# A prologue with the statistics of six tiles on ScalarE, another order of loads, values made in place, and two of four masks added by GpSimd

**Profile.** How to read it: one execution, slowest core, us unless ns; L and a number is a source line. 1 busy time by engine, 2 the same in 40 slices (tenths; PEclk the granted TensorE clock), 3 DMA queues, 4 the chain that set the end, 5 groups by cost and what they waited for, 6 DMA issues and landing times.

```text
span 203.5 us, 2413 instructions
## 1 busy us (share of the span) xinstructions
PE 142.2 (70%) x811; PEld 82.9 (41%) x811; DVE 157.9 (78%) x264; ACT 69.8 (34%) x96; POOL 133.4 (66%) x165
## 2 busy tenths in 40 slices
PE   0000002645467949799999999999999999999900
PEld 0000002544123434446646646656556566455500
DVE  2499999899957956998898898898997684773551
ACT  2202307885427163323623433343222214021000
POOL 2515633889459877789898889889898436244440
PEclk9999999965555999999999999999999999999995
DMA  6999995003992992101302302203203131133033
GB/s 226 333 384 394 387 388 167 0 0 54 140 202 43 143 196 51 39 13 54 105 30 73 106 16 89 89 17 103 65 38 108 52 103 52 55 103 103 14 141 103
DMA packets 11529, 24.31 MB, mean 119 GB/s; under 512 B 795, under 2 KB 1051, under 8 KB 11518
## 3 DMA queue, kind: packets, MB, share of 16 engines
q1 hardware_dynamic: 8126, 15.79, 21.4%
q0 software_dynamic: 3392, 8.39, 19.8%
HBM read 19.98 MB, written 4.19 MB: 119 GB/s over the span
## 4 chain that ended last, share of the span: by engine, by line
PE 51%; DMA 22%; DVE 10%; POOL 8%; SPq 5%; issue 2%; ACT 1%; DVEq 0%; POOLq 0%
PE scores L852 14%; PE scores L853 14%; PE scores L854 14%; DMA x_sb<-in_mask_Bx1xS_ff 13%; DMA ctx_sb<-in_ctx 7%; PE prod L839 5%; PE trans L845 3%; SPq L267 3%; POOL qw L326 2%; POOL val L332 2%; DMA z<-in_L_ffn_vector_pool,pool_row 2%; DVE idx L801 1%; POOL wlo L312 1%; PE trans L833 1%; SPq L275 1%
## 5 line engine op out<-in xcount | busy, mean ns | idle before, releaser
L852 PE MATMUL scores<-whi,z2lo 128*128 128x512 f16 (+1 forms) x192 | 65.6, 341 | 2.0 <-DVE z2lo L608 2.0
L853 PE MATMUL scores<-wlo,z2hi 128*128 128x512 f16 (+1 forms) x192 | 65.5, 341 | 0.0
L854 PE MATMUL scores<-whi,z2hi 128*128 128x512 f16 (+1 forms) x192 | 65.4, 340 | 0.0
L411 POOL DMA_INDIRECT z<-in_L_ffn_vector_pool,pool_row x16 | 18.9, 1182 | 26.9 <-DVE pool_row L803 22.4
L608 DVE SCALAR_TENSOR_TENSOR z2lo<-trans,z2hi 128x512 f16<-128x512 f32 x16 | 11.0, 689 | 22.0 <-ACT z2hi L475 22.0
L466 ACT COPY qxT<-trans 128x512 bf16<-128x512 bf16 x16 | 9.4, 585 | 51.2 <-PE trans L833 51.2
L852 PEld LDWEIGHTS scores<-whi,z2lo 128*128 128x128 f16 x192 | 18.7, 98 | 17.2 <-DVE z2lo L608 3.0
L854 PEld LDWEIGHTS scores<-whi,z2hi 128*128 128x128 f16 x192 | 18.7, 97 | 15.5 <-issue 0.3
L853 PEld LDWEIGHTS scores<-wlo,z2hi 128*128 128x128 f16 x192 | 18.8, 98 | 13.6 <-issue 0.2
L867 PE MATMUL prod<-ident,spread 128*128 128x128 f32 x2 | 0.9, 462 | 33.4 <-DVE spread L630 33.4
L801 DVE FIND_INDEX8 idx<-top,sums 128x8 uint32<-128x1251 f32 x16 | 23.3, 1454 | 0.0
(11 more groups left out here) (80 smaller groups left out, 234.4 us busy)
## 6 DMA issues: line engine op xcount, KB each, us to landing
ctx_sb<-in_ctx SPq DMA_DIRECT2D x4, 1024.0 KB, 13.7
x_sb<-in_mask_Bx1xS_ff POOLq DMA_DIRECT2D x4, 1024.0 KB, 11.6
out<-x_sb SPq DMA_DIRECT2D x15, 256.0 KB, 2.0
x_sb<-in_x SPq DMA_DIRECT2D x3, 1024.0 KB, 14.8
gate_sb<-in_L_ffn_gate_w SPq DMA_DIRECT2D x1, 1280.0 KB, 15.5
x_sb<-in_x SPq DMA_DIRECT2D x2, 512.0 KB, 3.7
gate_sb<-in_L_ffn_gate_w SPq DMA_DIRECT2D x1, 1024.0 KB, 14.8
gb<-in_L_ffn_gate_b SPq DMA_DIRECT2D x1, 625.5 KB, 11.8
```

What stands on the lines that cost most here:

```text
L411: pool.indirect_dma_start(out=z2[:, j, :], out_offset=None, in_=pool_rows, in_offset=bass.IndirectOffsetOnAxis(ap=pool_row[:, j:j + 1], ax ...
L852: pe.matmul(dst, z2lo[:, par, k, :], whi[:, k, lo:hi], start=k == 0, stop=False)
L853: pe.matmul(dst, z2hi[:, par, k, :], wlo[:, k, lo:hi], start=False, stop=False)
L854: last = pe.matmul(dst, z2hi[:, par, k, :], whi[:, k, lo:hi], start=False, stop=k == KT - 1)
```

**Old kernel.**

| what | value |
|---|---|
| median of 3 runs | 206.47 us (206.4 to 206.51) |
| the profiled execution's own time | 205.33 us |
| its span in the trace | 203.5 us |
| busy TensorE, VectorE, GpSimd, ScalarE | 142.2, 157.9, 133.4, 69.8 us |
| first scoring matmul starts | 64.99 us |
| the multiply of the powers on VectorE (line 573) at 47.26 (128x512), at 53.51 (128x1024) | 4.10, 0.43 us |
| TensorE busy in 91 to 190 us | 98.53 of 99 us |
| granted TensorE clock in 0 to 31, 45 to 66, 66 to 190 us | 1.00, 0.50, 1.00 |
| share of the chain that ended last: mask transfers | 13% |

**Reference program.**

```python
def _layernorm(x, axis=-1, eps=1e-05):
    m = jnp.mean(x, axis=axis, keepdims=True)
    v = jnp.var(x, axis=axis, keepdims=True)
    return (x - m) / jnp.sqrt(v + eps)

def _fp8_quant_dequant(x):
    amax = jnp.max(jnp.abs(x))                    # one maximum over the whole tensor
    scale = 448.0 / jnp.maximum(amax, 1e-12)
    q = jnp.clip(x * scale, -448.0, 448.0).astype(jnp.float8_e4m3fn)
    return q.astype(jnp.float32) / scale

def _L0_xattn_ref(input, weight, bias):
    return jnp.einsum('bmk,bkn->bmn', _fp8_quant_dequant(input), _fp8_quant_dequant(weight)) + bias

def _L0_ffn_ref(x, gate_w, gate_b, vector_pool):  # gate_w 1251 x 512, vector_pool 1250 x 33 x 512
    scores = jnp.einsum('bsh,vh->bsv', x, gate_w) + gate_b
    max_idx = jnp.argmax(scores, axis=-1)
    safe_idx = jnp.minimum(max_idx, num_vector - 1)
    replacement = vector_pool[safe_idx, 16]
    return jnp.where((max_idx == num_vector)[..., None], x, replacement)

# x, ctx: 4 x 512 x 512 f32; mask: 4 x 1 x 512
x = x + _L0_xattn_ref(_layernorm(x), ctx_2048, mask_Bx1xS2_ff0)
x = x + _L0_ffn_ref(_layernorm(x), gate_w, gate_b, vector_pool)
```

**Patch.** Statistics of tiles 4 to 9 are made on ScalarE (two passes a tile: mean, then the sum of squares about it). The loads are issued in another order, with x ahead of the gate weights and the masks of batches 0 and 1 loaded, broadcast over the partitions, into a buffer of their own. GpSimd adds those two masks by tile with tensor operations; the masks of batches 2 and 3 are still added by an accumulating transfer, and VectorE waits for each batch's mask where its first tile needs it. The scaled values are written over z and over ctx instead of into a ring of two buffers, and the powers have a ring of four. The units of quantisation hold tiles of one kind. The gate's scale comes from its sum of squares by integer shifts instead of a square root and a reciprocal. One leading gate slice instead of two is copied for GpSimd. The order of the prologue's pieces changes on every engine.

```diff
...
     NC = len(COLS)
-    assert TB == KT == TC == 4 and NT == 16
+    MS = 4
+    X_PIECES = ((0, 2), (2, 4), (4, 8), (8, 12), (12, 14), (14, 16))
...
-        FIRST_UNITS = [(("w", 0), ("w", 1)), (("w", 2), ("w", 3)), (("x", 0),), (("x", 1), ("x", 2)),
-                       (("x", 3), ("w", 4)), (("x", 4), ("w", 5)), (("w", 6), ("w", 7))]
-        NFIRST = len(FIRST_UNITS)
-        LAST_FIRST = NFIRST - 1
-        X0_UNIT = 2
-        LAST_STEP = NT - 7
-        def unit_of(n):
...
+        UNITS = [("w", 0, 2), ("w", 2, 2), ("x", 0, 1), ("x", 1, 2), ("x", 3, 1), ("w", 4, 2), ("w", 6, 2), ("x", 4, 2),
+                 ("w", 8, 2), ("x", 6, 2), ("w", 10, 2), ("x", 8, 2), ("x", 10, 2),
+                 ("w", 12, 2), ("x", 12, 2), ("w", 14, 2), ("x", 14, 2)]
+        NFIRST = 8
+        X0_UNIT, X1_UNIT = 2, 3
+        DVE_SHIFTS = [{1: 1, 2: 1, 4: 1, 6: 0, 0: 0}.get(u, 1) for u in range(len(UNITS))]
+        POOL_SHIFTS = [n - d for (_, _, n), d in zip(UNITS, DVE_SHIFTS)]
...
-        POOL_Z = (2, 3, 6, 7, 8, 9, 10, 11, 12, 13)
-        POOL_GATES = 2
+        POOL_Z = (2, 3, 6, 7, 10, 11, 15)
+        ACT_STATS = (4, 5, 6, 7, 8, 9)
+        POOL_GATES = 1
         LAST_PIECES = ((0, D // 2), (D // 2, D))
-        GATE_PIECES = ((0, GF // 2), (GF // 2, GF))
...
-            for t, loaded in ((0, x_in_first), (TC // 2, x_in[0])):
-                sp.dma_start(x_sb[:, t:t + TC // 2, :], x_rows[:, t:t + TC // 2, :]).then_inc(loaded, 16)
+            load_x(0)
+            load_x(1)
             load_ctx(0)
-            for c in range(1, NCH - 1):
-                load_x(c)
-                load_ctx(c)
+            load_x(2)
+            sp.dma_start(mask_sb[:, :, :], mask[0:MASK_ROWS, :, :].rearrange("b o s -> o b s").to_broadcast(
+                [P, MASK_ROWS, D])).then_inc(mask_loaded, 16)
+            load_ctx(1)
+            load_ctx(2)
+            load_x(3)
+            load_ctx(3)
+            load_x(4)
+            load_x(5)
             load_gate(0)
-            load_ctx(NCH - 1)
-            load_x(NCH - 1)
             load_gate(1)
-            sp.dma_start(gate_sb[0:GR, GF, :], gate_w[GF * P:G, :]).then_inc(gate_loaded[2], 16)
+            sp.wait_ge(tail_zeroed, 1)
+            load_gate(2)
             sp.dma_start(gb[:, :], gate_b.rearrange("(o g) -> o g", o=1).to_broadcast([P, G])).then_inc(gb_loaded, 16)
...
+            def source(u, lo, hi):
+                kind, t, _ = UNITS[u]
+                return (ctx_sb if kind == "w" else z_sb)[:, t + lo:t + hi, :]
+            def shift(u):
+                lo, hi = DVE_SHIFTS[u], UNITS[u][2]
+                pool.wait_ge(magic_done, u + 1)
+                pool.tensor_tensor(source(u, lo, hi), source(u, lo, hi), magic[:, u % MS, lo:hi, :],
+                                   ALU.add).then_inc(shifted_pool, 1)
...
+            def quantise(u, lo=0, hi=None):
...
+                kind, t, n = UNITS[u]
...
+                pool.tensor_tensor(dst, source(u, lo, hi), magic[:, u % MS, lo:hi, :], ALU.subtract).then_inc(quant_pool, 1)
+            def add_mask_row(t):
+                pool.tensor_tensor(x_sb[:, t, :], x_sb[:, t, :], mask_sb[:, t // TB, :], ALU.add).then_inc(xm_done, 1)
...
             def add_mask(b):
-                if b == 0:
-                    pool.wait_ge(st_done, NT)
-                    pool.wait_ge(z_done, NT - len(POOL_Z))
-                    pool.wait_ge(z_pool_done, len(POOL_Z))
                 pool.dma_start(x_sb[:, b * TB:(b + 1) * TB, :],
                                mask[b:b + 1, 0:1, :].to_broadcast([P, TB, D]), accum_op=ALU.add).then_inc(masked[b], 16)
...
+            def add_epsilon(lo, hi):
+                if lo in ACT_STATS:
+                    pool.wait_ge(squares_done, sum(t < hi for t in ACT_STATS))
+                    pool.tensor_scalar(small[:, 0, lo:hi], squares[:, lo:hi], 1.0 / D, LN_EPS, ALU.mult, ALU.add).then_inc(var_eps, 1)
+                else:
+                    pool.wait_ge(mv_done, sum(t not in ACT_STATS for t in range(hi)))
+                    pool.tensor_scalar(small[:, 0, lo:hi], mv[:, lo:hi, 1], LN_EPS, 1.0, ALU.add, ALU.mult).then_inc(var_eps, 1)
+                    pool.tensor_scalar(small[:, 1, lo:hi], mv[:, lo:hi, 0], -1.0, 0.0, ALU.mult, ALU.add).then_inc(mean_negated, 1)
...
             pool.wait_ge(power_set, 1)
-            for t in POOL_Z:
-                if t % TC in (0, 2):
-                    if t == NT - TC:
-                        shift(0, slice(0, 1), w0_shifted)
-                    if t % TC == 0 or t < 2 * TC:
-                        coefficients(t // TC)
-                        pool.wait_ge(coef_done, t // TC + 1)
-                pool.tensor_scalar(z_sb[:, t, :], x_sb[:, t, :], small[:, 2, t:t + 1], small[:, 3, t:t + 1],
-                                   ALU.mult, ALU.add).then_inc(z_pool_done, 1)
-            shift(0, slice(1, 2), shift_done)
-            pool.wait_ge(w0_shifted, 1)
-            quantise_first(0)
-            shift(1, slice(1, 2), shift_done)
-            pool.wait_ge(w2_shifted, 1)
-            quantise_first(1)
-            add_mask(0)
+            add_epsilon(0, 4)
+            coefficients(0, 1, 1)
+            layernorm(0)
+            pool.wait_ge(mask_loaded, 16)
+            normalised(0)
+            for t in range(TB):
+                add_mask_row(t)
+            add_epsilon(4, 8)
+            pool.wait_ge(means_done, 4)
+            coefficients(1, 2, 1)
+            layernorm(1)
+            normalised(1)
+            add_mask_row(4)
+            add_mask_row(5)
+            add_epsilon(8, 10)
+            add_epsilon(10, 12)
+            pool.wait_ge(means_done, 6)
+            coefficients(2, 4, 2)
+            layernorm(2)
+            add_mask_row(6)
+            add_mask_row(7)
+            add_epsilon(12, 16)
+            coefficients(3, 5, 3)
+            layernorm(3)
+            shift(0)
+            quantise(0)
+            shift(1)
+            quantise(1)
             gate_rest(0)
-            add_mask(1)
-            quantise_first(3)
+            quantise(X1_UNIT, 0, 1)
+            shift(X1_UNIT)
             coefficients2(0, 0)
-            gate_rest(1)
+            quantise(X1_UNIT, 1, 2)
+            normalised(3)
+            quantise(4)
+            shift(5)
+            quantise(5)
             add_mask(2)
+            coefficients2(1, 1)
+            shift(6)
+            quantise(6)
             add_mask(3)
-            def shift_w4():
-                shift(4, slice(1, 2), w4_shifted)
-                pool.wait_ge(w4_shifted, 1)
-            quantise(FIRST_UNITS[4], 4, 0, 3, shift_w4)
-            coefficients2(1, 1)
-            pool.wait_ge(qx_T, 1)
-            quantise_first(5)
-            shift(LAST_FIRST, slice(0, 2), w_shifted)
+            pool.wait_ge(qx_T, 2)
+            shift(7)
+            quantise(7)
             coefficients2(2, 0)
-            quantise_first(LAST_FIRST)
...
-                    if len(unit) == 2:
-                        pool.wait_ge(magic_done, n + NFIRST + 1)
-                        pool.tensor_tensor(val[:, (j + NFIRST) % 2, 1, :], val[:, (j + NFIRST) % 2, 1, :],
-                                           magic[:, (j + NFIRST) % 2, 1, :], ALU.add).then_inc(shift_pool_done, 1)
+                u = n + NFIRST
+                if u < len(UNITS):
+                    pool.wait_ge(shifted_dve, dve_shifts(u))
+                    shift(u)
                 if ahead(n, 3):
                     coefficients2(n + 3, (j + 3) % 2)
-                if unit:
-                    pool.wait_ge(qx_T, n + 2 + (n >= LAST_STEP - 1))
-                    quantise(unit, n + NFIRST, (j + NFIRST) % 2, (j + 5 + (n == LAST_STEP)) % 4,
-                             step=n if len(unit) == 2 else None)
+                if u < len(UNITS):
+                    kind, t, _ = UNITS[u]
+                    if kind == "x":
+                        pool.wait_ge(qx_T, t - 2)
+                    quantise(u)
...
+            def values(kind, t, n):
+                src, s, done = (ctx_sb, 1, wval_done) if kind == "w" else (z_sb, 0, xval_done)
+                act.activation(src[:, t:t + n, :], src[:, t:t + n, :], ACT.Copy, scale=qscale[:, s:s + 1]).then_inc(done, n)
...
+            def statistics(lo, hi, piece):
+                act.wait_ge(x_in[piece], 16)
+                for t in range(lo, hi):
+                    act.activation(qw[:, TB + ACT_STATS.index(t), :], x_sb[:, t, :], ACT.Copy, scale=-1.0 / D,
+                                   accum_out=small[:, 1, t:t + 1]).then_inc(means_done, 1)
+                for t in range(lo, hi):
+                    act.wait_ge(means_done, sum(u <= t for u in ACT_STATS))
+                    act.activation(qw[:, TB + len(ACT_STATS) + ACT_STATS.index(t), :], x_sb[:, t, :], ACT.Square, bias=small[:, 1, t:t + 1],
+                                   accum_out=squares[:, t:t + 1]).then_inc(squares_done, 1)
...
+            layernorm(0)
+            statistics(4, 8, 2)
```

(233 more changed lines are left out.)

212 lines of the change are left out of this document (95 added, 117 removed).

**Effect.** Slower: a run takes 3.1% more time than it did.

| | before | after |
|---|---|---|
| median | 206.44 us (205.38 to 206.51, 4 runs) | 212.41 us (211.18 to 213.03, 4 runs) |
| ratio to before | | 1.0311 (95% interval 1.0264 to 1.0358) |
| the profiled execution: time, span | 205.33, 203.5 us | 212.74, 210.9 us |
| first scoring matmul starts | 64.99 us | 67.59 us |
| transposes of normalised tile 1, 2, 3 start | 73.96, 81.89, 91.48 us | 79.71, 91.02, 98.91 us |

The kernel became slower by 3.1%: the medians differ by 5.97 us, the two profiled executions by 7.41. In the profiles the transposes of tile 3 are 7.43 us later and the span is 7.4 us longer: the whole loss is made ahead of them. It is largest at tile 2, whose transposes are 9.13 us later; behind them the kernel before had a gap on TensorE, up to 86.05 us, that is gone now.

A forecast was written before the change was run, and what follows sets the result against it. TensorE, nearly always busy from about 65 us, was taken to bound the kernel by its scoring start and early idling; about 7 us earlier, not all arriving, gave a net 4.5 to 5 us: 201.5 us, range 197.5 to 205.5.

The forecast's parts named there:

- The start of tile 0's scaling at about 41 us: VectorE, prologue: with six tiles' statistics (3.9 us) on ScalarE and x loaded some 2 us earlier, scaling starts about 41, not 45.21.
- About 4 us back between that scaling and the product of tile 0: VectorE: without GpSimd's mask transfer beside it the 4.10 us multiply returns about 3 us; the 1.16 us mask 0 wait goes.
- The first scoring about 7 us earlier, near 58: TensorE: the earlier scaling, faster multiply and missing mask wait together start the first scoring about 7 us earlier, near 58.
- Passes of GpSimd ahead of the coefficients of tiles 1 and 2: GpSimd: quantisations of 1.13 us a tile come first, so tile 1's transposes come about 68, tile 2's about 79 us.
- The last masks' wait of 1.93 us gone, then the old pace: Each batch waits for its own mask, so the 1.93 us stall goes; TensorE then runs at its old pace.
- The strongest way to the slower end: GpSimd, in order, slowed by VectorE's 16-bit passes and two mask issues, brings tile 2's coefficients after 88 us: about 208 us.

**Why the prediction was wrong.**

The main cause of the slower time is the order of work, not its amount. GpSimd idled 11.88 us in front of x tile 3, since VectorE's pieces for it had been placed behind tile 0's second LayerNorm and the last gate slice. Seven passes, two mask issues and tile 1's coefficients then came one behind the other between 69.9 and 88.1 us, and x tiles 4 and 5 and tile 2's coefficients, which TensorE needs while it scores its second tile, stand last among them. With VectorE's pieces for x tile 3 and two ctx tiles moved ahead of the product of tile 1, and ScalarE's scaling of the ctx tiles with them, the ratio to the kernel before went from 1.0311 to 1.0044; with the last gate slice moved behind the transposes of x tile 2 as well it went to 0.9913 (0.9883 to 0.9942), 203.92 us. Nothing was taken out for that.

Beside the kernel before, the loss has two parts. There GpSimd began x tile 3 only 3.12 us earlier (66.79 for 69.91), and had done a subtraction and the mask issues of batches 2 and 3 in the time in which it now idled. From there to the end of tile 2's coefficients it took 13.8 us before and 19.9 after, since those two issues, the quantisation of ctx tiles 6 and 7 and x tile 5 had come to stand between. The two parts, 3.1 and 6.1 us, make up the 9.1 us by which tile 2's transposes were late. Putting the mask issues back into the idle time is the other obvious cure, and no run tested it.

- **The start of tile 0's scaling at about 41 us: wrong by 5 us.** It came at 46.09 us, 0.88 us later than before. The prediction credited a lighter VectorE and loads of x 2 us earlier. The load of x tiles 8 to 11 was not earlier: VectorE waited for it till 22.44 us, and in the kernel before it had made the statistics of these tiles from 19.16 us on. VectorE was busy 24.01 us of the first 31 before and 20.49 us after, but the time freed became waits: 2.27 us for ctx tiles 4 to 7, where VectorE had made statistics before. With the statistics of six tiles back on VectorE the kernel took 212.96 us against 212.41, ratios to the kernel before of 1.037 and 1.0311 with overlapping intervals, and the scaling came 0.06 us later, or 1.0 us counted from the loads. Behind the loads nothing was shorter: two passes for ctx tiles 2 and 3 took 1.48 and 2.23 us beside GpSimd's passes, against 0.69 and 0.43 us for the ones on ctx tiles 0 and 1, and an addition was put ahead of the x maximum.
- **About 4 us back between that scaling and the product of tile 0: right in size, wrong in cause.** It was 4.8 us: from the scaling to the addition of the product 12.6 us before (45.21 to 57.80) and 7.8 after (46.09 to 53.91). The prediction blamed a mask issue for the 4.10 us multiply. In the kernel before with GpSimd's subtraction over 1251 columns moved away and both mask issues left there, the multiply took 0.29 us, and the wait for mask 0 grew from 1.16 to 4.88 us, the time staying at 205.98. In the changed kernel the same subtraction holds another instruction, an addition of 2.95 us that takes 0.69 elsewhere. So the mask was the bound behind the stretched multiply, and the gain came because it went. The bound then was the product itself, which TensorE began at 51.86 us behind the transposes of the third gate slice; VectorE waited 1.05 us for it, and its stretched addition cost nothing.
- **The first scoring about 7 us earlier, near 58: the first of the two steps that failed, and the smaller.** It came at 67.59 us, 2.60 later than before. The terms named, 4.2, 3 and 1.16 us, add up to 8.4, of which the prediction counted 7. The rest of the way, from the addition of product 0 on, it took to be unchanged. From that addition of product 0 to the first scoring it took 7.2 us before and 13.7 after, 6.5 more: TensorE's transposes of the last gate slice stood ahead of tile 1's product and of x tile 2's transposes, ScalarE's copy for x tile 2 waited for them, and tile 0's second LayerNorm, whose coefficients were ready at 56.90 us, stood behind that copy and started at 62.80. Last of all the first scoring waited 1.14 us for the low part of that slice. With that slice moved behind, and the LayerNorm ahead of it, the first scoring came at 64.81 us and the time was 209.83: 1.4% of the 3.1.
- **Passes of GpSimd ahead of the coefficients of tiles 1 and 2: the right engine, but its wait put at nothing. This is the step that failed and cost most.** The prediction had tile 1's transposes at 68 and tile 2's at 79; they came at 79.71 and 91.02. It counted GpSimd's passes and no wait for what VectorE makes for them. In the trace the two came 9.8 and 21.1 us behind the start of the pass for x tile 3, so that times of 68 and 79 put that start near 58 us (an estimate from these two distances). It was at 69.91, after 11.88 us of waiting for VectorE. With VectorE's pieces moved up the wait was 1.97 us and 2.7% came back. Nor was the place of tile 1's coefficients the point: with only tile 1's coefficients moved ahead, the gap of 5.02 us at tile 1 went, one of 7.30 us appeared a tile later, and the time was 213.54 us.
- **The last masks' wait of 1.93 us gone, then the old pace: right.** In 91 to 190 us TensorE was busy 98.77 us, 98.53 before. It was worth about what was forecast: tile 3's transposes followed tile 2's by 7.89 us for 9.59 before, so the delay fell from 9.13 to 7.43 us there. TensorE's gap of 1.53 us, which the masks' wait had made behind tile 2's transposes, is gone.
- **The strongest way to the slower end, tile 2's coefficients after 88 us and 208 us in all: it came about, in part for another reason.** They were made from 88.22 to 89.81 us, with 212.41 us for the 208 named. The reason given was GpSimd's passes slowed by VectorE's 16-bit passes, and two mask issues. The mask issues stood in the way; the slowing was small (1.45 to 1.66 us for passes that take 1.15 undisturbed), and the late start wasn't named.

What TensorE's waits cost beyond themselves shows in its clock: after the 5.02 us of idle time, the twelve matmuls of 227 columns took 2.28 us (80.59 to 82.87, granted clock 0.50, the lower level of 1.2 GHz) where the same twelve took 1.18 a tile later (91.45 to 92.63, granted clock 1.00, the higher level of 2.4 GHz). The granted mean in 65 to 92 us was 0.77 against 0.98.

On the stretched passes the Trainium skill, "SBUF — State Buffer", section "Who interferes with whom", says that VectorE and GpSimd share a pair of SBUF ports, that a VectorE instruction with two inputs in SBUF contends for it with a GpSimd instruction that reads SBUF, as does one in a mode with two ports, and that whichever is issued first blocks the other. By that rule, the trace agrees for the addition with two SBUF inputs: it is recorded 0.16 us behind the subtraction's start and took 2.95 us, 0.69 without, with its end 0.54 us behind the subtraction's (52.86 and 52.32). For the 4.10 us multiply the recorded starts disagree with the order: it stands at 47.26 us, 0.70 us ahead of the subtraction that it outlasted by 0.31 us.

**What to carry to other kernels.**

When a change reorders several in-order queues, follow each queue's first wait, not only the durations: for every piece, write down which engine feeds it and what stands ahead of the feeder in the feeder's queue. A starved queue didn't catch up here: its work landed later in one block and showed as gaps on another engine, and mending the first gap only moved it one tile on. Work taken off an engine that waits for loads can turn into waits instead of time: here 3.5 us less busy time gave 1 us at most.

**What the runs showed of the hardware.**

One GpSimd subtraction over 128x1251 (2.6 to 3.1 us) held a VectorE instruction on 128x512 to its end: a multiply on bf16 took 4.10 us instead of 0.29, an f32 addition 2.95 instead of 0.69. That it was the subtraction is shown for the multiply alone, by moving the subtraction away; what held it in the 0.70 us ahead of the subtraction's recorded start no run shows. Two mask issues from GpSimd in 3.15 us left the same multiply at 0.29 us. And VectorE's f32 maximum over 128x2048, one input, took 2.28 us while GpSimd added over 128x1024 beside it, the 2.28 us that it took at 12.38 as well.
